# Two PSUM banks for the table's products instead of four, and two for the denominators and the transposes, in the settle stages of a graph network kernel

## What was changed

The denominators are folded ahead of the flips and into two banks by turns, so that the semaphore `divided` goes away. The transposes have two banks in the stage with the inner layernorm. The products of the table go to two banks, one for even and one for odd tiles, instead of four, one for each tile of a quad; a product waits until the product two tiles before it, in the same quad or the one before, has been copied out.

```diff
--- before.py
+++ after.py
@@ -433,8 +433,7 @@
         if divide:
             epsilon, heads, pattern = divide
             den = s.sb("den", [P, Q, heads])
-            p_den = s.ps("p_den", [P, Q, R])
-            divided = s.sem("divided")
+            p_den = [s.ps(f"p_den{b}", [P, Q, R]) for b in two]
         if inner:
             bias_gamma_beta = s.sb("rows3", [P, 3, D])
             x_beta = s.sb("x_beta", [P, TN, D])
@@ -443,8 +442,8 @@
             xt = [s.sb(f"xt{b}", [P, Q, P]) for b in two]
             rows = [s.sb(f"rows{b}", [P, Q, table.width]) for b in two]
             blank = s.sb("blank", [P, R])
-            p_xt = s.ps("p_xt", [P, Q, P])
-            p_rows = [s.ps(f"p_rows{t}", [P, table.width]) for t in range(Q)]
+            p_xt = [s.ps(f"p_xt{b}", [P, Q, P]) for b in (two if inner else range(1))]
+            p_rows = [s.ps(f"p_rows{b}", [P, table.width]) for b in two]
             cleared, loaded, weights, transposed, xt_ready, multiplied, rows_even, rows_odd, blanked = (
                 s.sem(n) for n in ("cleared", "loaded", "weights", "transposed", "xt_ready", "multiplied", "rows_even",
                                    "rows_odd", "blanked"))
@@ -535,16 +534,14 @@
                     pe.wait_ge(taken, q - 1)
                 if paired:
                     pe.wait_ge(pairs_ready, 2 * (q + 1))
+                if divide:
+                    for t in range(a, z):
+                        nc.tensor.matmul(p_den[q % 2][:, t - a, 0:heads], c.den[:, t * P:(t + 1) * P],
+                                         c.fold[:, 0:heads], start=True, stop=True)
                 for t in range(a, z):
                     for k in range(copies):
                         last = nc.tensor.matmul(p_y[q % 2][:, t - a, :], c.acc[:, k, t * P:(t + 1) * P], c.ident[:],
                                                 start=k == 0, stop=k == copies - 1)
-                if divide:
-                    if q:
-                        pe.wait_ge(divided, q)
-                    for t in range(a, z):
-                        last = nc.tensor.matmul(p_den[:, t - a, 0:heads], c.den[:, t * P:(t + 1) * P],
-                                                c.fold[:, 0:heads], start=True, stop=True)
                 last.then_inc(flipped, 1)
 
             def transpose(q):
@@ -552,10 +549,10 @@
                     return
                 a, z = quads[q]
                 pe.wait_ge(applied, q + 1)
-                if q:
-                    pe.wait_ge(xt_ready, q)
+                if q >= len(p_xt):
+                    pe.wait_ge(xt_ready, q + 1 - len(p_xt))
                 for t in range(a, z):
-                    last = nc.tensor.transpose(p_xt[:, t - a, :], c.x[:, t, :], c.ident[:])
+                    last = nc.tensor.transpose(p_xt[q % len(p_xt)][:, t - a, :], c.x[:, t, :], c.ident[:])
                 last.then_inc(transposed, 1)
 
             def hidden(q):
@@ -578,11 +575,10 @@
                     pe.wait_ge(weights, 1)
                 pe.wait_ge(xt_ready if table.hidden is None else ht_ready, q + 1)
                 for t in range(z - a):
-                    if q and t % 2 == 0:
-                        pe.wait_ge(rows_even, evens[q - 1] + t // 2 + 1)
-                    elif q:
-                        pe.wait_ge(rows_odd, odds[q - 1] + t // 2 + 1)
-                    nc.tensor.matmul(p_rows[t][:], (ht if table.hidden is not None else xt)[q % 2][:, t, :],
+                    before = (rows_even if t % 2 == 0 else rows_odd, (evens if t % 2 == 0 else odds)[q] + t // 2)
+                    if before[1]:
+                        pe.wait_ge(*before)
+                    nc.tensor.matmul(p_rows[t % 2][:], (ht if table.hidden is not None else xt)[q % 2][:, t, :],
                                      table.w_row[:], start=True, stop=True).then_inc(multiplied, 1)
 
             for i in range(QUADS + LAG):
@@ -623,7 +619,7 @@
                     act.wait_ge(multiplied, quads[q - 2][1])
                 elif q >= 2:
                     act.wait_ge(hid, q - 1)
-                nc.scalar.copy(xt[q % 2][:, 0:z - a, :], p_xt[:, 0:z - a, :]).then_inc(xt_ready, 1)
+                nc.scalar.copy(xt[q % 2][:, 0:z - a, :], p_xt[q % len(p_xt)][:, 0:z - a, :]).then_inc(xt_ready, 1)
 
             def hidden_out(q):
                 if not 0 <= q < QUADS:
@@ -642,7 +638,7 @@
                     act.wait_ge(stored[q % 2], 16 * len(table.stores) * (q // 2))
                 for t in range(1, z - a, 2):
                     act.wait_ge(multiplied, a + t + 1)
-                    nc.scalar.copy(rows[q % 2][:, t, :], p_rows[t][:]).then_inc(rows_odd, 1)
+                    nc.scalar.copy(rows[q % 2][:, t, :], p_rows[1][:]).then_inc(rows_odd, 1)
 
             for i in range(QUADS + LAG):
                 if inner:
@@ -688,9 +684,8 @@
                 if q >= 3:
                     dve.wait_ge(applied, q - 2)
                 if divide:
-                    chain(nc.vector.tensor_scalar(den[:, 0:size, :], p_den[:, 0:size, 0:heads], epsilon, 1.0e-30,
+                    chain(nc.vector.tensor_scalar(den[:, 0:size, :], p_den[q % 2][:, 0:size, 0:heads], epsilon, 1.0e-30,
                                                   ALU.add, ALU.max))
-                    dve.sem_inc(divided, 1)
                     chain(nc.vector.reciprocal(den[:, 0:size, :], den[:, 0:size, :]))
                     order = "p t d h" if pattern == "(d h)" else "p t h d"
                     by_head = f"p t {pattern} -> {order}"
@@ -733,7 +728,7 @@
                     dve.wait_ge(stored[q % 2], 16 * len(table.stores) * (q // 2))
                 for t in range(0, z - a, 2):
                     dve.wait_ge(multiplied, a + t + 1)
-                    nc.vector.tensor_copy(rows[q % 2][:, t, :], p_rows[t][:]).then_inc(rows_even, 1)
+                    nc.vector.tensor_copy(rows[q % 2][:, t, :], p_rows[0][:]).then_inc(rows_even, 1)
 
             chain(nc.vector.memset(eps[:], EPS))
             if inner:
```

## The program it belongs to

```python
edge_index = jnp.stack([src, dst])
x = _layernorm(x + _L0_gnn_ref(x, src, dst, ...))              # attention over edges, 8 heads
x = _layernorm(x + _L1_gnn_ref(x, edge_index, edge_weight))    # 10 propagation steps
x = _layernorm(x + _L2_gnn_ref(x, edge_index, ...))            # GAT, 4 heads, with a layernorm inside
x = _layernorm(x + _L3_gnn_ref(x, edge_index, edge_attr_9, ...))  # tensor product of edges
```

```python
alpha = ex / (denom[dst] + 1e-16)
out = jax.ops.segment_sum(alpha[:, :, None] * xw[src], dst, num_segments=N)
```

## Baseline

| | before |
|---|---|
| median of the runs | 3774.3 us |
| the profiled execution, its own time | 3773.53 us |
| its span | 3771.7 us |
| busy PE / DVE / ACT / POOL | 3108.8 / 1989.5 / 1128.0 / 1716.4 us |
| stretch of fin0 | 1048 to 1103 us |
| stretch of fin1 | 2503 to 2540 us |
| stretch of fin2 | 3110 to 3186 us |
| stretch of fin3 | 3748 to 3771 us |

### One profiled run, no edit

The page is one execution under the profiler, slowest core; times in us unless marked ns, Lnnn a source line. Parts: engine busy times, 40 slices in busy tenths (PEclk is TensorE's granted clock), DMA queues, the critical chain, the costliest instruction groups (busy, mean ns, idle before and its releaser), DMA issues. The chain is left out here.

```text
span 3771.7 us, 65126 instructions
## 1 busy us (share of the span) xinstructions
PE 3108.8 (82%) x17339; PEld 2161.4 (57%) x17339; DVE 1989.5 (53%) x6084; ACT 1128.0 (30%) x3628; POOL 1716.4 (46%) x1715
## 2 busy tenths in 40 slices
PE   5577777777759699999999999986677765989997
PEld 3466666666545255555555555544555553988887
DVE  5789999999930000000000000027999986777776
ACT  2333333333310000000000000027888864333332
POOL 3457777777667200000000000016777754777774
PEclk8666666666679799999999999997888777999999
DMA  8964444343228585575575567544333322555553
GB/s 301 359 205 117 118 114 120 113 121 114 77 105 296 180 288 197 212 273 183 198 284 202 196 228 259 184 164 105 76 77 77 77 56 97 135 137 138 139 138 101
DMA packets 279319, 618.44 MB, mean 164 GB/s; under 512 B 111517, under 2 KB 196307, under 8 KB 250880
## 3 DMA queue, kind: packets, MB, share of 16 engines
q1 hardware_dynamic: 195920, 448.75, 34.7%
q0 software_dynamic: 80480, 166.61, 16.6%
q10 hardware_dynamic: 2848, 2.29, 0.2%
HBM read 557.59 MB, written 59.88 MB: 164 GB/s over the span
## 5 line engine op out<-in xcount | busy, mean ns | idle before, releaser
L1496 PE MATMUL prop_p_h<-prop_ring,all_acc 128*128 128x448 f32 (+1 forms) x2520 | 954.8, 539 | 12.2 <-DMA prop_ring<-scratch_A 12.2
L1496 PEld LDWEIGHTS prop_p_h<-prop_ring,all_acc 128*128 128x128 f32 x2520 | 476.9, 190 | 471.2 <-issue 458.2
L1545 DVE SCALAR_TENSOR_TENSOR all_acc<-prop_p_h,all_acc 128x448 f32<-128x448 f32 (+1 forms) x70 | 43.5, 621 | 1167.9 <-PE prop_p_h L1496 1163.0
L378 POOL COPY fin_w_row<-all_ident 128x128 f32<-128x128 f32 x1 | 0.3, 287 | 1212.9 <-POOLq L66 1212.9
L1709 PE MATMUL tp_p_sum<-tp_pick,tp_msg 128*128 128x128 f32 x4160 | 491.5, 278 | 70.2 <-DVE tp_msg L1664 70.1
L954 POOL DMA_INDIRECT attn_gat<-scratch_kv_rows,all_index x416 | 413.9, 995 | 254.5 <-issue 168.3
L1709 PEld LDWEIGHTS tp_p_sum<-tp_pick,tp_msg 128*128 128x128 f32 x4160 | 474.1, 193 | 88.0 <-issue 75.4
L1613 POOL DMA_INDIRECT tp_gat<-scratch_tp_rows,all_index x416 | 420.6, 1011 | 143.5 <-issue 104.5
L814 POOL DMA_INDIRECT scratch_A<-matrix_add,matrix_to x416 | 407.3, 979 | 154.2 <-issue 116.4
L954 POOL DMA_INDIRECT gat_gat<-scratch_xw_rows,all_index x416 | 406.6, 977 | 147.3 <-issue 127.3
L1575 ACT COPY all_acc<-prop_p_t 128x512 f32<-128x512 f32 (+1 forms) x70 | 37.8, 540 | 1358.8 <-PE prop_p_t L1472 1358.8
(11 more groups left out here) (251 smaller groups left out, 4897.6 us busy)
## 6 DMA issues: line engine op xcount, KB each, us to landing
prop_ring<-scratch_A SPq DMA_DIRECT2D x180, 1600.0 KB, 7.9
scratch_A<-fill_zeros SPq DMA_DIRECT2D x25, 1600.0 KB
attn_win<-scratch_q_rows SPq DMA_DIRECT2D x416, 64.0 KB
attn_key_row<-scratch_key SPq DMA_DIRECT2D x104, 256.0 KB
prop_kept<-scratch_A SPq DMA_DIRECT2D x8, 1600.0 KB, 16.9
attn_gat<-scratch_kv_rows,all_index POOLq DMA_INDIRECT x416
scratch_A<-matrix_add,matrix_to POOLq DMA_INDIRECT x416
gat_gat<-scratch_xw_rows,all_index POOLq DMA_INDIRECT x416
```

Source lines behind the costliest of these rows:

```text
L1496: last = nc.tensor.matmul(p_chunk[n], h[:, k, :], rows[:, a:z], start=k == 0, stop=ends)
L1545: nc.vector.scalar_tensor_tensor(ht[:, a:z], p_chunk[n], 1.0 - ALPHA, x01[:, a:z], ALU.mult, ALU.add).then_inc(evacuated, 1)
```

## Measured

Run time went up by 0.80%.

The changed kernel took 3803.7 us (median of 4 runs, 3803.1 to 3807.4) against 3774.6 us before: 1.0080 times the time, 95% interval 1.0065 to 1.0093, 29 us slower.

The account below looks back on a forecast made before the run. No touched settle stage was taken as bound by TensorE's busy time, but by the order in which each engine walks its list. 0 us for the first stage, 9 for the second and 10 for the third gave 19 us: 3793 us, range 3785 to 3801.

Parts of the forecast that it names:

- The main cause: Settle stages with a table: products 2 and 3 wait for copies of 0 and 1, delaying the next flip; 19 us in all.
- The stage without a division: Second settle stage: takes 2.2 us later for quads 3 to 5, about 1.5 for quad 6, 1 in the tail; 9 us.
- the tail: End of a settle stage: about 1 us lost in the second stage, 2 us in the third.
- the term for the stage with the inner layernorm: Third settle stage: copies before product, flips and folds; 3.1 us for quads 4 and 5, 1.4 for quad 6; 10 us.
- The parts forecast to give nothing: First settle stage: second denominator bank's gain hidden by ScalarE's idle time, 0 us; second transpose bank: nothing, products already waited.

## Afterwards

### Why the direction was right and the size was wrong

The changed kernel was forecast 19 us slower, at 3793 us with a range up to 3801, and was 29 us slower, at 3803.7 us.

A settle stage takes the 25 tiles in quads of four (the last has one), one in each turn: TensorE flips the quad and, where there is a division, folds its denominators; VectorE takes it; and an earlier quad's products go through the product banks and are copied out.

- **The main cause was foreseen.** With two banks instead of four, the third and fourth product of a quad wait until the first and second have been copied out, and TensorE's fixed list has the next quad's flip and fold behind them. VectorE and ScalarE make those copies late in their turn, so the flip, for which VectorE had waited 0.7 us at most in these turns, now stands between the copies and VectorE's next take. The two product banks alone, with nothing else of the change, took 3801.3 us against 3773.8. With the two banks kept and the third and fourth product moved behind the next flip, the kernel took 3785.0 us: more than half of the loss was gone.
- **The stage without a division was 1.6 us off.** Forecast 9 us, measured 10.65. A take 2.2 us later for each full quad was forecast; two turns grew by 2.2 and 2.3 us, from about 4.0 to 6.3. A third grew by 3.6: its flip took 1.92 us instead of 1.05, at a granted clock of 0.52 for the stretch. The last, short quad cost 2.3 us instead of 1.5, and the tail, from the last take to the next stage, 0.3 instead of 1.
- **The step that failed: the size of the term for the stage with the inner layernorm.** Forecast 10 us, measured 20.27. The sum took the flips at 1.95 us and the folds at 0.95, their durations in the kernel before at a granted clock of 1.00, and a product at 0.7, and did not ask whether TensorE would have that clock behind its new waits. It waited 3.45, 4.25 and 4.67 us for VectorE's copy in the last three turns before the tail, and what came behind ran at a granted clock of 0.50 or 0.51: flips 3.76 and 3.51 us, folds 1.71, a product 1.35. VectorE waited 5.77 and 5.52 us for its takes of the two full quads, and these turns grew by 7.1 and 7.2 us where 3.1 was forecast; the short quad's grew by 3.7 where 1.4 was.
- **For one turn the clock is shown as the reason, not only seen beside it.** In the changed kernel the clock was already at 0.50 when the first of these waits began, and at 0.50 behind it. With extra matmuls in that wait, whose result nobody reads, it was at 1.00 behind them; the same flips took 2.03 us, and the turn grew by 3.4 us over the kernel before, close to the 3.1 forecast, instead of 7.1. In the next turn the clock fell before the flips in spite of the extra matmuls, and the turn grew by 5.4 us instead of 7.2. The stage was 88.8 us long instead of 96.1. The Trainium skill, "TensorE: Matmul & The Clock Gate", section "What's actually happening", says that the engine's clock is let through in full or in half by how busy it has been of late. The granted clocks of 1.00 and 0.50 in these stretches agree.
- **A smaller miss in the same term.** The sum put one product of 0.7 us between the copy and the fold, and two stand there: at full clock they took 1.45 us together.
- **The tail was undersized as well.** From the take of the last quad to the next stage the forecast allowed 2 us; it grew by 3.8 us (18.5 to 22.3), and by 2.1 us with the extra matmuls. Against all this the take of the fourth quad came 1.5 us earlier in the changed kernel's stage than before; why is open.
- **The parts forecast to give nothing gave nothing that the total shows.** The first settle stage stayed at 55.6 us, as ScalarE is idle for 17.8 us at its end while GpSimd scatters; its takes came about 2 us later, within that idle time. The second bank of the transposes was taken away in the run with the extra matmuls, and no wait for it showed. The second bank of the denominators and the folds ahead of the flips were not run alone; the change in full had a ratio of 1.0080 and the product banks alone 1.0075, which their intervals don't tell apart.

What stays open: how much of the 9.2 us that were left in the stage with the inner layernorm, with the products moved, is the half clock and how much the later copies. The traces show both. Open too is why the clock fell in the second filled turn.

### What to carry to other kernels

Before you cut the banks of a product, look where its copies stand in the other engines' lists and what stands behind the product in TensorE's own, since all of that inherits the wait; if banks must go, move the blocked products behind the work that others wait for. When a change makes TensorE wait some microseconds between batches, price what comes behind the wait at both levels of the clock. The Trainium skill, "Perfetto Trace Analysis", section "Optimizing Tensor Performance", advises to rotate independent groups of matmuls through banks so that copying one overlaps the next. Two rotating banks cost 27.5 us here, where the copies stood late in the other engines' lists, and four had cost no such wait; three were not tried.

### What the runs showed of the hardware

The clock did not change at the edge of a wait. In the run with extra matmuls in the waits, the products and folds right behind a wait of 1.54 us ran at 1.00, and the flips right behind them, with no pause in between, took 3.66 us at 0.53. One turn later a wait of the same 1.54 us was followed by products, a fold and flips all at 1.00. In the changed kernel the flips and transposes of one turn ran at 0.50, and the products right behind them, after a pause of 0.68 us, took 1.45 us at 1.00. So the length of the last wait alone does not tell which of the two levels the next matmuls get, and filling a wait helped in one turn (11.3 us instead of 15.0) and only in part in the next (13.0 instead of 14.8).

In the last settle stage, which the diff leaves alone, VectorE waited 2.04 us for the first flip in the changed kernel's profile and 3.52 us in that of the kernel before: the 1.5 us by which that stage differed. So a stage with the same code can differ by that much between two executions.
